# The branch input of the last two blocks: from VectorE to TensorE, in a fused Mamba, MLP and hyper-connection kernel

**Profile.** The page is one execution under the profiler, slowest core; times in us unless marked ns, Lnnn a source line. Parts: engine busy times, 40 slices in busy tenths (PEclk is TensorE's granted clock), DMA queues, the critical chain, the costliest instruction groups (busy, mean ns, idle before and its releaser), DMA issues.

```text
span 925.0 us, 18172 instructions
## 1 busy us (share of the span) xinstructions
PE 795.1 (86%) x5480; PEld 713.3 (77%) x5480; DVE 782.0 (85%) x3806; ACT 435.0 (47%) x1125; POOL 161.7 (17%) x286
## 2 busy tenths in 40 slices
PE   7799999999997897999999999999999999991000
PEld 7688788788785786899999999989999899980000
DVE  6898888888887456658899899899899899999987
ACT  6456556556557444332232641651562643633263
POOL 2223123123112000100100200100122121221233
PEclk9899999999999999999999999999999999995555
DMA  8102011011016054542322332324365453532454
GB/s 326 64 24 69 1 70 68 0 68 45 3 43 250 35 173 122 148 156 58 104 59 68 104 103 62 101 69 126 88 142 148 94 126 115 115 69 47 80 99 94
DMA packets 40629, 86.38 MB, mean 93 GB/s; under 512 B 4832, under 2 KB 7520, under 8 KB 40032
## 3 DMA queue, kind: packets, MB, share of 16 engines
q1 hardware_dynamic: 34064, 73.58, 24.6%
q0 software_dynamic: 6480, 11.80, 7.7%
HBM read 57.31 MB, written 16.25 MB: 80 GB/s over the span
## 4 chain that ended last, share of the span: by engine, by line
PE 40%; DVE 14%; ACT 4%; DMA 4%; issue 2%; POOL 0%; SPq 0%; POOLq 0%; DVEq 0%; ACTq 0%
PE bank L170 26%; PE bank L2508 12%; DMA down_lo_scr<-dn_lo 2%; DVE colv L1856 2%; DVE colv L1859 2%; DVE pm L1862 2%; DVE rowv L1849 2%; DVE pm L1852 2%; DVE rowv L1846 1%; ACT prod L2401 1%; DMA dn_raw<-in_down_w 1%; PE bank L2532 1%; PE bank L2522 1%; DVE ybr L1895 1%; ACT L2333 1%
## 5 line engine op out<-in xcount | busy, mean ns | idle before, releaser
L170 PE MATMUL bank<-h_hi,up_hi 128*128 128x256 f32 x448 | 128.8, 287 | 4.2 <-DVE up_lo L1495 4.2
L170 PE MATMUL bank<-h_hi,gate_hi 128*128 128x256 f32 x448 | 127.9, 285 | 1.5 <-ACT th_early L2333 0.8
L170 PE MATMUL bank<-h_lo,up_hi 128*128 128x256 f32 x448 | 126.7, 283 | 0.0
L170 PE MATMUL bank<-h_hi,up_lo 128*128 128x256 f32 x448 | 126.6, 283 | 0.0
L170 PE MATMUL bank<-h_hi,gate_lo 128*128 128x256 f32 x448 | 125.4, 280 | 0.0
L170 PE MATMUL bank<-h_lo,gate_hi 128*128 128x256 f32 x448 | 124.9, 279 | 0.0
L2340 ACT CAST g_hi<-th 128x256 fp32r<-128x256 f32 x100 | 40.5, 405 | 138.0 <-DVE th L1534 135.6
L1077 PE MATMUL bank<-u_hi,win_hi 128*128 128x256 f32 x320 | 98.5, 308 | 3.4 <-DVE u_lo L753 1.6
L2333 ACT ACTIVATE th<-bank 128x256 f32<-128x256 f32 x100 | 38.3, 383 | 120.5 <-PE bank L170 119.3
L2508 PE MATMUL bank<-dn_hi,g_hi 128*128 128x512 f32 x224 | 90.1, 402 | 2.9 <-DVE g_lo L1542 2.6
L1077 PE MATMUL bank<-u_hi,win_lo 128*128 128x256 f32 x320 | 91.1, 285 | 0.0
(11 more groups left out here) (260 smaller groups left out, 2134.6 us busy)
## 6 DMA issues: line engine op xcount, KB each, us to landing
dn_lo<-down_lo_scr SPq DMA_DIRECT2D x98, 256.0 KB, 2.7
mix<-prod POOLq DMA_DIRECT2D x32, 256.0 KB, 3.6
x_t<-in_x SPq DMA_DIRECT2D x8, 512.0 KB, 4.0
h_scr<-h SPq DMA_DIRECT2D x8, 512.0 KB, 2.6
h2t_scr<-h2t SPq DMA_DIRECT2D x8, 512.0 KB, 2.9
h_first<-h2t_scr SPq DMA_DIRECT2D x8, 512.0 KB, 4.1
hm<-h_scr SPq DMA_DIRECT2D x8, 512.0 KB, 3.6
xs<-in_x SPq DMA_DIRECT2D x8, 512.0 KB, 4.6
```

The lines of the kernel that those rows point to most:

```text
L170: ins = t_.matmul(out, wv[:, j, k * P:k * P + P], hv[:, m % 2, k, :], start=(n == 0), stop=(n == 3 * KD - 1))
```

**Old kernel.**

| | before |
|---|---|
| time, median of 3 runs (lowest to highest) | 927.77 us (927.58 to 929.04) |
| the profiled execution's own time, and its span | 927.04 us, 925.0 us |
| busy share of the span: PE, DVE, ACT, POOL | 86%, 85%, 47%, 17% |
| from 834 to 862 us of the span: DVE busy | 27.96 of 28.00 us |
| from 863 to 884 us: DVE, ACT, PE busy | 21.00, 4.73, 0.00 of 21.00 us |
| from 884 to 907 us: DVE, ACT busy | 19.76, 14.57 of 23.00 us |

**Task.**

```python
def _L0_ffn_ref(x, W_res, W_pre, W_post, H_res_base, H_pre_base, H_post_base, gate, W_branch):
    ...                                          # logits of x_norm for the three mixers
    H_res = sinkhorn_log(H_res_logits)           # 50 rounds on a 4x4 matrix for each token
    H_pre = jax.nn.softmax(H_pre_logits, axis=-1)
    H_post = jax.nn.softmax(H_post_logits, axis=-1)
    g = jax.nn.sigmoid(gate)[0]
    H_res = (1.0 - g) * I + g * H_res
    x_streams = x.reshape(B, T, n, C)            # n = 4 streams of C = 128
    x_pre = jnp.einsum('btnc,btn->btc', x_streams, H_pre)
    y = x_pre @ W_branch
    x_mixed = jnp.einsum('btij,btjc->btic', H_res, x_streams)
    y_distributed = jnp.einsum('btc,btn->btnc', y, H_post)
    return (x_mixed + y_distributed).reshape(B, T, nC)

x = hidden_states                                # 2 x 1024 tokens of 512
x = x + _layernorm(_L0_attn_ref(_layernorm(x)))  # Mamba-2 and a gated MLP
x = x + _layernorm(_L0_ffn_ref(_layernorm(x)))
```

**Change tried.** For the last tile, VectorE no longer makes x_pre with eight operations (two blocks of four streams). Instead ScalarE writes, for each block, four 128x128 diagonal matrices (the identity scaled by each token's weight of one stream), and TensorE multiplies each stream by its diagonal and sums the four products in PSUM, which gives x_pre already transposed. The diagonals lie in buffers that are free by then (half of `hm`, and `tr`). The waits for the normalized streams and for the old branch buffer move from VectorE to TensorE and ScalarE, and the planner no longer counts the eight steps of VectorE.

```diff
+            def diagonal(b, n):
+                return (hm[:, 1, n * P:n * P + P], tr[:, n * P:n * P + P])[b - LATE[0]]
...
                         while any(due.get(("share", b), 0 if b < 0 else 1e9) + 1.3 > now[0]
                                   for b in (m * CA - YB, m * CA - YB + 1) if b not in OWN_BLOCKS):
                             yield None
+                        if m == NA - 1:
+                            for b in LATE:
+                                due["diagonals", b] = max(now[0] + 0.1, due.get(("diagonals", b - 1), 0) + 1.2)
+                                at = bank_session(due["diagonals", b] + 1.2, "branch transpose", b)
+                                due["x pre copy", b] = scalar_slot(at + 1.0)
+                                due["branch", b] = tensor_slot(due["x pre copy", b] + 0.4)
+                                due["branch copy", b] = scalar_slot(due["branch", b] + 0.4)
+                                bank[1] += 1
+                                bank[0] = due["branch copy", b] + 0.4
+                            yield 0.1
+                            return
                         s = Steps(dve, xp_step, 6)
                         s.begin(m)
                         dve.wait_ge(sm_ready, UNIT[m] + 1)
-                        if m == NA - 1:
-                            dve.wait_ge(xn_ready, NBLK)
...
+                    def diagonals(b):
+                        act.wait_ge(sm_ready, UNIT[b // CA] + 1)
+                        act.wait_ge(x1_ready, NBLK)
+                        act.wait_ge(lg_done, NBLK)
+                        act.wait_ge(xp_ready, b)
+                        for n in range(4):
+                            ins = a.activation(diagonal(b, n), ident[:, :], ACT.Copy, scale=block_share(b, n))
+                        ins.then_inc(xp_ready, 1)
+
                     def xpre_copy(b):
                         act.wait_ge(xpt_done, b + 1)
                         if b > 0:
                             act.wait_ge(br_done, b)
+                        if b in LATE:
+                            act.wait_ge(ini_ready, inits.index(b - YB) + 1)
                         a.copy(xpt[:, :], b_tr[:, XT0:XT0 + P]).then_inc(tr_free, 1)
...
                     def branch_transpose(b):
                         pe.wait_ge(xp_ready, b + 1)
                         pe.wait_ge(tr_free, copies["branch transpose", b])
+                        if b in LATE:
+                            pe.wait_ge(xn_ready, NBLK)
+                            for n in range(4):
+                                ins = t_.matmul(b_tr[:, XT0:XT0 + P], xs[:, b % XS, n * P:n * P + P], diagonal(b, n),
+                                                start=(n == 0), stop=(n == 3))
+                            ins.then_inc(xpt_done, 1)
+                            return
                         t_.transpose(b_tr[:, XT0:XT0 + P], ybr[:, b % YB, :], ident[:, :]).then_inc(xpt_done, 1)
```

More of the change, by code:

```diff
@@ L1899, in x_pre @@
                                         ins.then_inc(xp_ready, 1)
-                                        at = bank_session(now[0] + (0.4 if m == NA - 1 else 1.2), "branch transpose", b)
+                                        at = bank_session(now[0] + 1.2, "branch transpose", b)
                                         due["x pre copy", b] = scalar_slot(at + 0.3)
-                                        due["branch", b] = tensor_slot(due["x pre copy", b] + (0.4 if m == NA - 1 else 1.1))
+                                        due["branch", b] = tensor_slot(due["x pre copy", b] + 1.1)
                                         due["branch copy", b] = scalar_slot(due["branch", b] + 0.4)
@@ L2428, in streams_work @@
                         for _, step in planned(("transpose copy", "exps", "x pre copy", "branch copy", "share",
-                                                "product", "mix norm", "x1 again", "x scaled", "pair product"), t0, t1):
+                                                "product", "mix norm", "x1 again", "x scaled", "pair product",
+                                                "diagonals"), t0, t1):
+                            if step[0] == "diagonals":
+                                diagonals(step[1])
                             if step[0] == "pair product":
```

**Outcome.** New time over old: 0.9967, so close to no change.

The changed kernel took 925.80 us (median of 22 runs, 922.42 to 929.73) against 929.06 us for the kernel before (22 runs, 924.72 to 932.88). The ratio is 0.9967, with a 95% interval of 0.9954 to 0.9981: about 3.1 us faster (the two medians differ by 3.26 us). Single executions of either kernel differ by up to 8 us, so the parts of a profile say more here than one total.

The account below looks back on a forecast made before the run. VectorE's gapless Sinkhorn rounds of the last tiles were taken to set the end. Removing eight x_pre operations frees 1.6 us, counted as 1.5 us, and added work costs nothing: 927.8 - 1.5 = 926.3 us, range 924.3 to 928.5 us.

Parts of the forecast that it names:

- the right row: Last tiles: VectorE's gapless row of Sinkhorn rounds sets the end, and the eight x_pre operations taken out lie in it.
- What one operation costs: VectorE's Sinkhorn row: 0.43 us spacing less 0.23 us per Sinkhorn pair leaves 0.20 us per x_pre operation, 1.6 us for eight.
- What of it arrives: At the end, not all 1.6 us need arrive, as ScalarE's scaling of the pair's inputs follows DMA sums; 1.5 us counted.
- What is added: Eight diagonals, about 2.6 us, on mostly idle ScalarE and eight small products on idle TensorE; neither should reach the end.
- the way to the other side: Diagonals delay ScalarE's earlier-block products 2.6 us; VectorE waits in Sinkhorn rounds; 1.6 us gained, about 3.5 us lost: 929.7 us.
- reordering: The planner also reorders the steps; named among reasons why not all of the 1.6 us need arrive, with no size.
- the likeliest case: Whole kernel's time within 0.2% of before: chance 0.49, against 0.36 for faster and 0.15 for slower by over 0.2%.

Follow-up runs that it names:

- second comparison: The changed kernel run once more, unaltered, against the kernel before: 925.56 us against 927.09 us, ratio 0.9986 (0.9967 to 1.0005).

**Why the prediction had the right row and still counted too little.**

**The main cause.** The kernel became faster because eight operations left VectorE's row of Sinkhorn rounds, which has no gap and sets the end. From the last tile's first exponential to VectorE's last operation (the tail) the kernel before took 86.66 us and the changed one 84.92 us (85.01 us in a second profile). With the eight operations put back, and all the new work of ScalarE and TensorE kept, it took 86.67 us again.

**What one operation costs (right).** The prediction took it that one pair of Sinkhorn operations stands between two x_pre operations, 0.43 us apart, which left 0.20 us for each and 1.6 us for all. The timeline has just that order; the same seven pairs took 3.25 us with the eight operations and 1.61 us without them, so 1.64 us. That so small an operation costs 0.2 us fits the rows around it: a reciprocal of 8 elements took 0.20 us and a multiplication of 32 took 0.19 us. The Trainium skill, "VectorE: DVE Perf Modes", section "The TRN2 errata", says that every VectorE instruction on SBUF pays a fixed latency whatever its size; these durations agree. By its figures (58 cycles and one per element at 0.96 GHz) an operation of 128 elements would take 0.19 us and eight of them 1.55 us, an estimate close to the 1.64 us. By the same figures an operation of 32 elements would take 0.09 us, an estimate under what the rows show: the seven pairs without x_pre between them took 0.115 us for each operation, so here the measurement decides.

**What of it arrives (failed).** The prediction cut the sum to 1.5 us, because the scaling of the two blocks before the last, on ScalarE, follows DMA sums that do not get faster. It is true that they do not: the first product of those blocks began 52.40 us into the tail before and 52.50 us after, and their last sum was issued 66.70 us into it before and 67.26 us after. But VectorE's statistics, which ask for the sums, had time to spare: the sum took about 3.3 us to land, so 3.0 us were left before. The statistics moved from 73.00 to 71.27 us into the tail, with about 0.7 us left, and the scaling moved with them. So all of the 1.64 us arrived: the tail was 1.74 us shorter, and 1.65 us in a second profile of the changed kernel. Nothing had to be taken off.

**What is added (right at the end, not on the way).** The prediction said that ScalarE is mostly idle there and that nothing reaches the end. Without the diagonals the tail was 85.01 us, so they cost nothing. But the prediction saw only their 2.6 us. Block 10 is one of two earlier blocks whose mixing still runs in the tail. The first diagonals stood in ScalarE's fixed order ahead of that block's branch share and waited 7.05 us for the softmax; the share began 9.13 us into the tail instead of 0.83 us, and the block's first product 11.47 us instead of 6.95 us. Of these 4.52 us the diagonals themselves took 2.35 us, the share that the wait had pushed behind them 1.17 us, and the longer wait the other 1.00 us. This is the way to the other side that the prediction had named: VectorE waiting for block 10's DMA sums. By the same landing time of 3.27 us the slack (from the landing of the last sum to the statistics that ask for it) fell from 4.35 us to 0.94 us. With each diagonal written twice it was used up: VectorE waited 0.74 us, and the tail was 85.86 us. The prediction's price for this, about 3.5 us, has no row behind it.

That the slack was enough hangs on the planner as well, whose reordering the prediction named without a price. In the changed kernel block 10's statistics stand 16 operations later in VectorE's order, so they were asked for 29.55 us into the tail and not, as the 1.64 us alone would have it, at 29.34 - 1.64 = 27.70 us. The sum landed at 28.61 us: at its old place VectorE would have waited about 0.9 us, an estimate from these rows that no run tested.

**The sum (too small against the first comparison).** Forecast were 926.3 us, 1.5 us less than before, and, as the likeliest case, a difference within 0.2%. The time was 925.80 us and the ratio 0.9967 (0.9954 to 0.9981), about 3.1 us; a second comparison gave 0.9986 (0.9967 to 1.0005). The tail accounts for 1.74 us, or 0.19% (1.65 us in the second profile). The step that missed is the count of what arrives; for the other 1.3 us of the first comparison no row of the tail is left. Ahead of the tail both kernels run the same instructions in the same order, and its start lay anywhere from 832.60 to 835.69 us in six profiles. That the rest is such spread is likely and not shown. That 926.3 us lies so close to 925.80 us is in part luck: the forecast started from 927.8 us, and the kernel before took 929.06 us in the first comparison.

**What to carry to other kernels.**

Where an engine works through a chain without a gap, price an operation squeezed into it by start-to-start times: the distance with it less the distance of the chain's own steps. The Trainium skill, "Perfetto Trace Analysis", section "Optimizing Scalar/DVE Operations", says that work may be moved to ScalarE when VectorE is saturated; here the 1.74 us agree. But look first at what the moved work waits for and what stands behind it in its new engine's order: here the step behind it began 8.3 us later and the products behind that 4.5 us later, of which the moved work itself took 2.35 us, and of 4.35 us of slack 0.94 us were left.

When single executions spread by 8 us and the effect is 2 us, cut the profile at an event just ahead of the change: the lengths behind that cut agreed within 0.1 us between executions with the same work on VectorE and no wait there (84.92, 85.01 and 85.01 us; 86.66 and 86.67 us).

**What the runs showed of the hardware.**

Summing four streams through diagonals is no cheap transpose in f32. At a granted clock of 0.50 (1.2 GHz) the four products of one block took 2.04 us, where the plain transpose in the kernel before took 0.48 us; each timeline below is TensorE's, of the kernel before and of the changed one.

```profile
846.88 0.48 PE L2547 MATMUL bank<-ident,ybr 128*128 128x128 f32 x1 [14.37 <-DVE ybr L1895]
```

```profile
842.61 2.04 PE L2576 MATMUL bank<-hm,xs 128*128 128x128 f32 x8 [11.45 <-DVE xs L1708]
```

TensorE idles there, so it costs this kernel nothing.
